# Two-layer graph network on eight cores: the last five adjacency steps wait for the landing two steps back

## The edit

`LIMIT_FROM` maps a number of steps to the step from which a DMA of `adj_in` waits for the landing that many steps back. The smallest number that applies is taken. With 256 steps the new entry applies to steps 251 to 255, that is to eight DMAs: three whole tiles, the two pieces of step 254 and the three of step 255. They wait for the landings of steps 249 to 253 (the whole tile) where they waited for those of steps 248 to 252. Nothing else is changed.

```diff
@@ -139,7 +139,7 @@
     assert all(units_in(p) == SLOW for p in range(SLOW_FROM, WHOLE))
     LOOPED = range(CHUNKS, WHOLE * CHUNKS)
     UNITS_LOOPED = (WHOLE - 1) * TJ
-    LIMIT_FROM = {5: OWN_STEPS[-1] - 7, 4: OWN_STEPS[-1] + 1, 3: OWN_STEPS[-1] + 9}
+    LIMIT_FROM = {5: OWN_STEPS[-1] - 7, 4: OWN_STEPS[-1] + 1, 3: OWN_STEPS[-1] + 9, 2: STEPS - 5}
     LAST_SLOT_WAIT = STEPS - 1 - ADJ_RING
```

## The computation

```python
def _L0_gnn_ref(x, adj, W, b):
    a = (adj == 1).astype(x.dtype)
    deg = jnp.sum(a, axis=1, keepdims=True)
    agg = jnp.einsum('ij,jf->if', a, x) / deg
    return agg @ W.T + b

def _L1_gnn_ref(h, adj, W, a):
    wh = h @ W
    wh1 = wh @ a[:F_OUT, :]
    wh2 = wh @ a[F_OUT:, :]
    e = wh1 + wh2.T
    e = jnp.where(e > 0, e, ALPHA * e)
    e = jnp.where(adj > 0, e, NEG_BIG)
    attention = jax.nn.softmax(e, axis=-1)
    h_prime = attention @ wh
    return jax.nn.elu(h_prime)

h = jnp.maximum(_layernorm(x, axis=-1), 0.0)
x = x + _L0_gnn_ref(h, adj, L0_gnn_W, L0_gnn_b)
h = jnp.maximum(_layernorm(x, axis=-1), 0.0)
x = x + _L1_gnn_ref(h, adj, L1_gnn_W, L1_gnn_a)
```

## Where the time went without the edit

| what | value |
|---|---|
| median of 3 runs | 828.11 us (827.61 to 830.11) |
| profiled execution | 832.57 us, span of its slowest core (core 4) 830.8 us |
| spans of the cores | 828.0 to 830.8 us |
| mean granted TensorE clock | 0.961 to 0.977 |
| TensorE matmul busy | 656.8 us (79%) |
| VectorE busy | 569.5 us (69%) |
| ScalarE busy | 209.6 us (25%) |
| hardware DMA queue | 273.30 MB, 97.6% of 16 engines' span |
| HBM traffic | 272.76 MB read, 329 GB/s over the span |

### Its profile

The page is one execution under the profiler, slowest core; times in us unless marked ns, Lnnn a source line. Parts: engine busy times, 40 slices in busy tenths (PEclk is TensorE's granted clock), DMA queues, the critical chain, the costliest instruction groups (busy, mean ns, idle before and its releaser), DMA issues. The chain is left out here.

```text
span 830.8 us, 14175 instructions; the slowest of 8 cores (828.0 to 830.8 us)
## 1 busy us (share of the span) xinstructions
PE 656.8 (79%) x5440; PEld 548.3 (66%) x5440; DVE 569.5 (69%) x1367; ACT 209.6 (25%) x455; POOL 25.8 (3%) x31
## 2 busy tenths in 40 slices
PE   4898656657669798896988879887888879877896
PEld 3797545545458677775867767666676758766785
DVE  6766547677676857767686676857657578667666
ACT  5574117678530200102020010201101020112222
POOL 0001000000000000000000000000000001100000
PEclk9899999999999899999999999899998999999999
DMA  9999999999999999999999999999999999999993
GB/s 280 336 339 343 337 334 336 343 343 333 335 316 317 334 334 332 345 338 339 342 338 332 338 335 339 335 339 343 336 342 334 344 338 338 343 339 342 333 330 109
DMA packets 38495, 273.86 MB, mean 330 GB/s; under 512 B 4273, under 2 KB 4658, under 8 KB 5554
## 3 DMA queue, kind: packets, MB, share of 16 engines
q1 hardware_dynamic: 38450, 273.30, 97.6%
HBM read 272.76 MB, written 0.52 MB: 329 GB/s over the span
## 5 line engine op out<-in xcount | busy, mean ns | idle before, releaser
L1014 PE MATMUL agg_ps<-h,eq 128*128 128x258 f16 x4032 | 507.2, 281 | 146.5 <-PEq L348 120.5
L1014 PEld LDWEIGHTS agg_ps<-h,eq 128*128 128x128 f16 x4032 | 393.7, 100 | 246.9 <-issue 156.1
L734 DVE TENSOR_SCALAR eq<-adj_in 128x2048 f16<-128x2048 int32 (+1 forms) x259 | 315.1, 1217 | 219.8 <-DMA adj_in<-in_adj 213.2
L1057 PE MATMUL strip_ps<-y,prob 128*128 (+1 forms) x1024 | 127.1, 277 | 6.3 <-issue 4.2
L1057 PEld LDWEIGHTS strip_ps<-y,prob 128*128 128x128 f32 x1024 | 119.5, 192 | 9.5 <-issue 6.1
L472 ACT ACTIVATE agg_raw<-agg_ps 128x258 f32<-128x258 f32 x63 | 23.7, 386 | 362.2 <-PE agg_ps L1014 360.7
L864 DVE SCALAR_TENSOR_TENSOR prob<-r_row,g_col,mask 128x1024 f32<-128x1024 f32 (+3 forms) x67 | 82.7, 1236 | 3.0 <-ACT g_col L543 0.8
L461 ACT ACTIVATE gt<-adj_in,cst 128x2048 uint8<-128x2048 int32 x32 | 63.3, 1997 | 47.0 <-DMA adj_in<-in_adj 47.0
L417 POOL TENSOR_TENSOR head<-head,a_and_b 128x512 f32<-128x512 f32 x16 | 20.1, 1262 | 682.0 <-DVE head L763 619.8
L763 DVE SCALAR_TENSOR_TENSOR head<-agg_raw,scale_deg,head 128x128 f32<-128x128 f32 x126 | 36.8, 347 | 1.5
L490 ACT ACTIVATE log_var<-mean_var,cst 128x4 f32<-128x4 f32 (+2 forms) x21 | 6.2, 297 | 118.8 <-DVE mean_var L772 118.8
(11 more groups left out here) (120 smaller groups left out, 227.4 us busy)
## 6 DMA issues: line engine op xcount, KB each, us to landing
adj_in<-in_adj SPq DMA_DIRECT2D x246, 1024.0 KB, 9.4
adj_in<-in_first_adj SPq DMA_DIRECT2D x8, 1024.0 KB, 22.5
head<-in_x SPq DMA_DIRECT2D x3, 1024.0 KB, 18.0
adj_in<-in_adj SPq DMA_DIRECT2D x3, 512.0 KB, 8.5
head<-in_x SPq DMA_DIRECT2D x1, 640.0 KB, 4.6
head<-in_x SPq DMA_DIRECT2D x1, 512.0 KB, 6.0
adj_in<-in_adj SPq DMA_DIRECT2D x2, 256.0 KB, 8.7
out_rows<-adj_in SPq DMA_DIRECT2D x2, 192.0 KB, 2.2
```

Of the source, the lines that this page charges most:

```text
L734: nc.vector.tensor_scalar(eq[:, g % EQ_RING, part], adj_in[:, g % ADJ_RING, part], 1.0, None, ALU.is_equal).then_inc(eq_made if g < CHUNKS ...
L1014: mm = nc.tensor.matmul(agg_ps[:, bank, 0:HW], rows, h[:, j, 0:HW], start=first, stop=last)
L1057: mm = nc.tensor.matmul(strip_out(i), prob[:, n % PROB_RING, i * P:(i + 1) * P], y[:, rows, :], start=(n == 0 and i % PER_BANK == 0), stop ...
```

## Expected

The prediction took the DMA queue to bound the kernel where the change acts. Up to 0.5 us of later landings, partly hidden, counted as 0.3 us: 828.11 + 0.3, about 828.4 us, range 826.9 to 830.3.

## On the chip

The kernel needs nearly the same time, 0.25% more.

The kernel with the change took 830.60 us (median of 10 runs, 828.72 to 832.71) against 828.22 us for the kernel before (10 runs beside it, 827.61 to 830.11). The ratio is 1.0025 with a 95% interval of 1.0015 to 1.0035, so the change costs 2.1 us, between 1.2 and 2.9 us.

A forecast was written before the change was run, and what follows sets the result against it.

The forecast's parts named there:

- The sum, +0.3 us: Whole kernel: up to 0.5 us of later landings at the end, partly hidden, counted as 0.3 us on 828.11 us.
- a queue that stays fed: Steps 251 to 255: two tiles in flight keep the DMA queue fed, with only the engines ahead of the slowest starving.
- the DMA queue bounds the stretch: Where the change acts, the DMA queue bounds the kernel: 337 GB/s at share 1.00, 3.1 us per 1 MB.
- at nearly the same moment: Steps 251 to 255: issues held back 3.1 us land after about 6.2 us instead of 9.1, at nearly the same moment.
- 0.9 us to spare: Behind each landing, the 2.2 us way to the next bytes fits into the remaining tile's 3.1 us.
- the engines that run ahead: Under the new limit, only DMA engines ahead of the slowest starve; up to 0.5 us of later landings at the end.
- part of it is hidden behind TensorE: Behind the landing of step 254's second piece, TensorE still has 4.48 us of work, hiding part of the later landings.
- a loss of 0.6 us in each of five steps: Steps 251 to 255: the gap behind each landing isn't filled, 831.1 us; chance of slower 0.13.
- the gain of 1 us: Before the end, fewer transfers in flight let the slowest DMA engine catch up, 827.1 us; chance of faster 0.07.

## Afterwards

### Why the sum was too small

The forecast was 828.4 us, no measurable change, with a range of 826.9 to 830.3 us. The kernel became 2.1 us slower (1.2 to 2.9), 0.25%, which is within the 0.3% that was called the same but clear of noise. The sum, +0.3 us, was too small by 1.8 us. The median itself, 830.60 us, lies just above the range; the 828.1 us of the forecast and 2.1 us more are 830.2 us, just inside it. That the result is still within 0.3% is owed to the small number of steps under the limit, and not to a queue that stays fed, as was argued.

**The main cause.** With two tiles in flight the DMA queue doesn't stay full, and each step under that limit costs about 0.4 us. The change puts five steps under it: 2.1 / 5 = 0.42 us. This is an average: in the two traces the three whole tiles cost 1.32 us together and the pieces of the last two steps 0.18 us, and with the limit on one of the two parts alone the kernel took 1.4 and 1.3 us more, each known to about 1 us. With the limit over 35 steps the kernel took 13.8 us more (12 to 16), 0.39 us each, so the loss grows with the number of steps and is neither a single gap nor a matter of the last pieces. On one core of that kernel's trace the rate fell from 338 GB/s at a DMA share of 1.00, with three in flight, to 308 GB/s at 0.96, with two. With a single tile in flight over the last five steps the kernel took 10.2 us more, 2.04 us per step.

**Right: the DMA queue bounds the stretch.** What it loses between the landing of step 248 and the last one, 1.50 us in the two traces, isn't made good anywhere.

**Wrong: "at nearly the same moment", after about 6.2 us.** It was argued that a DMA released one landing later, with one tile ahead of it instead of two, would land when it did before. A whole tile with one other in flight landed 7.0 us after its issue (mean of steps 251 to 253 on eight cores; 6.9 us in the kernel with 35 such steps). Half of the surplus over 6.2 us, 0.4 us per tile, is the loss.

**Wrong: 0.9 us to spare.** The prediction set a way of 2.2 us from a landing to the next bytes against the 3.1 us of the tile that is left. The way was not sized too short: a tile alone landed after 4.8 us, 1.7 us more than its bytes take, and with one tile in flight the sixteenth packet of the next tile started 1.7 us after the landing. What was left out is that the 16 DMA engines don't reach a landing together. The trace has 16 landings for each tile, one for each engine's share; from the first to the last they were 2.7 us apart on average with three tiles in flight (steps 225 to 248 before), 1.5 us with two in the 35-step kernel, and about 0.5 us with one. The tile counts as landed only with the last. By then the fastest engine has worked 1.5 to 2.7 us on the next tile and has 0.4 to 1.6 us of it left, less than the way of 1.7 us, so it runs dry, while the slowest has its 3.1 us and doesn't. The prediction named the engines that run ahead and priced them at 0.5 us for all five steps. That the spread is what makes 1.7 us too long for 3.1 us is worked out from these numbers and not isolated by a run. Two comparisons support it: with the tiles fetched in two halves by columns, the release at the first half's landing instead of at the second's was worth 6.6 us over 35 steps, at otherwise equal DMAs, and with halves by partitions it was worth 7.8 us by the mean of the eight cores. But the halves themselves slowed the queue, and the time of before didn't come back.

The Trainium skill, page "DMA: Bandwidth & Descriptors", section "Anatomy of one DMA — SWDGE (gpsimd) path", states for DMAs that GpSimd issues a fixed cost of about 2.0 us each, mostly for the confirmation that the last byte has landed. The DMAs here are SyncE's. The trace comes near the size, with 1.7 us above the bytes of a lone tile and 2.04 us per step lost without overlap, but not to that division: the landing came 0.3 us after the last packet's end, and the first packet 1.0 us after the issue. The same page, section "Why a DMA increments its semaphore by 16 and not by 1", states that the engines of one DMA finish independently and that only the full count of 16 means all data have landed. The 16 landings of each tile, 2.7 us apart before the change, agree.

**Wrong: part of it is hidden behind TensorE.** It was argued that TensorE's own work would cover part of the later landings, so that 0.5 us of them would count as 0.3. The mean time from the last landing to the end was 13.13 us before and 12.94 us after. What the last landing loses, the end loses.

**The rival forecasts.** For a slower kernel, a loss of 0.6 us in each of five steps, 831.1 us in all, was forecast as the strongest rival; its mechanism, an unfilled gap behind each landing, is what the runs showed, at 0.42 us. For the gain of 1 us it was argued that fewer tiles in flight let the slowest engine catch up. It does: the spread of steps 252 to 255 (first piece) fell from 2.4 to 2.7 us to 1.3 to 1.7 us. But no time came of it; by the reading above the engines came together because the fast ones waited.

**The slowest core pays more than the mean.** Over the runs of the 35-step kernel the mean of the cores' spans was 838.8 us against 826.8 us before, 12.0 us more, while the slowest core lost 13.8 us (842.3 against 828.5 us). The fastest and the slowest core of an execution were 7.5 us apart instead of 3.2 us. With the change of five steps they were 4.5 us apart. In its trace the time from the landing of step 248 to the last one was 22.1 to 24.6 us, where it was 21.5 to 22.5 us before. That the mean loss there, 1.50 us, is less than the 2.1 us of the measured time fits this.

### What to carry to other kernels

Count how much is still queued at the moment when the next DMA is released, and hold it against the way back plus the time by which the engines land apart, not against the way back alone: here 3.1 us of queue didn't cover 1.7 us of way and a spread of 1.5 to 2.7 us, and 6.2 us did. A price per step is best measured over many steps: 35 gave 13.8 us where five gave 2.1 us, close to the limit of what can be measured. When two profiled executions differ by more in a stretch that the change doesn't touch than in the one it does, compare stretches within each trace.

### What the runs showed of the hardware

- With one tile in flight, the landing came 0.3 us after the end of the tile's last packet and the first packet of the next tile 1.1 us after the landing (mean of eight cores, steps 252 and 253). For step 251 of the same kernel it came 1.0 to 2.3 us after the landing.
- Fetching the tile in two DMAs of 64 partitions each, one behind the other, brought the rate from 341 to 261 GB/s on core 0 at packets of equal size, which took 0.51 instead of 0.38 us, and cost 54 us over 35 steps. The Trainium skill, page "SBUF — State Buffer", section "Can I just issue two DMAs to hit both halves?", states that only a transfer over all 128 partitions reaches all ports. The lower rate agrees; the ports themselves no run here shows.
- Fetching it in two DMAs of half the columns kept the DMA engines of core 4 busy at 0.99 but moved 301 GB/s, with 0.21 us for a packet of 4 KB.
